# A transformer layer with routed experts on eight cores: own program for the last query tile, one-hot routing, paired roots, later reloads, earlier casts

## The edit

Four things. (1) In the projection the inverse roots go from GpSimd, one tile at a time, to VectorE, two tiles at a time; the key weights come in two halves; GpSimd issues all casts in a row once the value weights have come. (2) In attention the last four reloads of a shared block are issued 9 steps later. (3) The last query tile has a program of its own (tail_pe, tail_act, tail_dve, tail_sync): its four x tiles stay in SBUF with buffers of their own, all eight banks are used, ScalarE does the norm and half of the evacuations, and the gate is one Silu on ScalarE and one product on VectorE instead of Tanh and two products. (4) The table of tokens and weights is made by 32 fp32 matmuls of one-hot matrices that VectorE writes; scatters and the way through HBM go. The first expert block's gather and transposes come ahead of the end of the shared expert, the second gather ahead of most of the weight loads.

```diff
@@ proj_pool
-    def root(k):
-        ...
-    for k in range(32):
-        root(k)
-        if k % 2 == 1 and k // 2 < NCAST_S:
-            cast_shared(GP, E, S, k // 2)
+    GP.wait_ge(S["wv"], 16)
+    for k in range(NCAST_S):
+        cast_shared(GP, E, S, k)
     GP.wait_ge(S["castS"], 16 * NCAST_S)
     for k in range(NCAST_E):
         cast_expert(GP, E, S, k)
@@ proj_dve
+    def roots(k):
+        VE.tensor_scalar(E["NVP"][:], E["MVR"][:, i:i + 2, 1], EPS, None, ALU.add)
+        VE.drain()
+        rstd_columns(VE, E["NVP"][:], RS, E["NAP"][:])
+        VE.drain()
+        VE.scalar_tensor_tensor(out=E["NM"][:, k:k + 2], in0=E["MVR"][:, i:i + 2, 0], scalar=-1.0,
+                                in1=RS, op0=ALU.mult, op1=ALU.mult)
+        VE.drain().then_inc(S["st"], 1)
@@ attn_sync
         for i in range(4):
-            if tick == DT[52 + i] + 5:
+            if tick == DT[52 + i] + 14:
                 reload_y(f, 4 + i)
@@ tail_pe
+    for j in range(4):
+        project(j, 0)
+        project(j, 1)
+    transposes(0)
+    transposes(1)
+    router(0)
+    router(1)
+    transposes(2)
+    transposes(3)
+    router(2)
+    router(3)
+    for hc in range(16):
+        ...
+        if hc < 3:
+            TE.wait_ge(S["tg"], hc + 1)
+        else:
+            TE.wait_ge(S["hx"], hc - 2)
+        for k in range(2):
+            for dc in range(8):
+                mm = TE.matmul(PS[:, (2 * hc + k) % 6, :], W[:, dc, k, o:o + 128],
+                               E["XL2T"][:, dc, :], start=(dc == 0), stop=(dc == 7))
+            mm.then_inc(S["hw"], 1)
+        if hc == 2:
+            route_pe(nc, E, S)
+        if hc == 9:
+            TE.wait_ge(S["oh"], 1)
+            for i in range(32):
+                mm = TE.matmul(PS[:, 6, 0:2 * NB], E["OHA"][:, i, :],
+                               E["OHB"][:, i].rearrange("p w b -> p (w b)"),
+                               start=(i == 0), stop=(i == 31))
+            mm.then_inc(S["ohp"], 1)
+    ...
+            mm.then_inc(S["o2"], 1)
+            if i == 3:
+                expert_tokens(nc, E, S, 0)
@@ tail_dve
+    for _ in route_choose(nc, E, S):
+        pass
+    routing = itertools.chain(route_slots(nc, E, S), route_table(nc, E, S))
+    for hc in range(16):
+        VE.wait_ge(S["hs"], hc + 1)
+        VE.wait_ge(S["hw"], 2 * hc + 2)
+        VE.tensor_tensor(out=E["HT"][:, hc, :], in0=E[f"TH{hc % 2}"][:],
+                         in1=PS[:, (2 * hc + 1) % 6, :], op=ALU.mult).then_inc(S["hx"], 1)
+        if 2 <= hc < 8:
+            for _ in range(8):
+                next(routing, None)
+        if hc == 8:
+            for _ in routing:
+                pass
+        if hc == 9:
+            route_read(nc, E, S)
@@ experts_pool
-    for k in range(2):
-        for c in range(16):
-            if c % 8 == 0:
-                load13(0, 2 * k + c // 8)
-            GP.indirect_dma_start(
-                out=E["tokw"].rearrange("p (b w) -> (p b) w", w=2),
-                out_offset=off(ap=E["ROW"][:, k, c:c + 1], axis=0),
-                in_=E["TW"][:, k, c, :], in_offset=None).then_inc(S["tsc"], 16)
-    GP.wait_ge(S["tsc"], 16 * 32)
-    GP.dma_start(out=E["TOKW"].rearrange("p b w -> p (b w)"),
-                 in_=E["tokw"][:]).then_inc(S["tokw"], 16)
-    GP.wait_ge(S["tokw"], 16)
     GP.wait_ge(S["xst"], 16 * 16)
+    for c in range(4):
+        if c >= 1:
+            GP.wait_ge(S["hx"], 4 + 2 * c)
+        load13(0, c)
+    GP.wait_ge(S["tokw"], 1)
+    GP.wait_ge(S["pad"], 16)
     gather(0)
-    GP.wait_ge(S["unit"], 4 * NU)
+    for c in range(3):
+        load13(1, c)
+    GP.wait_ge(S["xt"], 1)
+    gather(1)
+    GP.wait_ge(S["o2"], 8)
     load2(0)
-    for c in range(4):
-        load13(1, c)
+    for j in range(4):
+        GP.wait_ge(S["of"][j], 16 * 2)
+    load13(1, 3)
+    load2(1)
     for b in range(4):
-        GP.wait_ge(S["out"][b], 16 * 8)
-    load2(1)
+        GP.wait_ge(S["out"][b], 16 * 6)
@@ experts_pe
-    TE.wait_ge(S["free"], 4 * NU)
-    tokens(0)
+    TE.wait_ge(S["y2"], 6)
```

More of the change, by code:

```diff
@@ L1 @@
+import itertools
 import numpy as np
@@ L217, in memory @@
     sb("QSAMP", [128, 8, 512], BF16, va + 58368)
-    at = up
+    sb("XYT", [128, 4, 1024], F32, va + 49152)
+    sb("XLT", [128, 4, 1024], F32, kf)
+    sb("X32T", [128, 4, 8, 128], F32, kf + 16384)
+    for i, at in enumerate((14176, 12128)):
+        sb(f"TH{i}", [128, 512], F32, at)
+    sb("OHA", [128, 32, 128], F32, va + 8192)
+    sb("OHB", [128, 32, 2, NB], F32, va + 24576)
+    sb("iota", [128, 128], F32, va + 66048)
+    at = va
     for name, shape, dt in (
@@ L265, in rstd_newton, with rstd_columns @@
         VE.tensor_tensor(out=Y, in0=Y, in1=A2, op=ALU.mult)
+def rstd_columns(VE, V, Y, A):
+    VE.tensor_scalar(Y.bitcast(I32), V.bitcast(I32), -0.5, 1597463007.0, ALU.mult, ALU.add)
+    for _ in range(3):
+        VE.drain()
+        VE.tensor_tensor(out=A, in0=Y, in1=Y, op=ALU.mult)
+        VE.drain()
+        VE.scalar_tensor_tensor(out=A, in0=A, scalar=-0.5, in1=V, op0=ALU.mult, op1=ALU.mult)
+        VE.drain()
+        VE.scalar_tensor_tensor(out=Y, in0=A, scalar=1.5, in1=Y, op0=ALU.add, op1=ALU.mult)
 def kq_index(s, k):
@@ L324, in proj_pool @@
     GP = nc.gpsimd
-    GP.dma_start(out=E["WK"][:], in_=E["d_wkT"].rearrange("(c p) e -> p c e", p=128)
-                 ).then_inc(S["wk"], 16)
+    for h in range(2):
+        GP.dma_start(out=E["WK"][:, :, 512 * h:512 * h + 512],
+                     in_=E["d_wkT"].rearrange("(c p) e -> p c e", p=128)[
+                         :, :, 512 * h:512 * h + 512]).then_inc(S[f"wk{h}"], 16)
     GP.dma_start(out=E["WQ"][:], in_=E["d_wqT"].rearrange("(c p) e -> p c e", p=128)
@@ L416, in proj_pe @@
         for p in range(8):
+            if s == 0 and p == 4:
+                TE.wait_ge(S["wk1"], 16)
             head_pair(s, p, E["WK"])
@@ L545, in values @@
                        ).then_inc(S["ve"], 1)
-    for k in range(4):
+    for k in range(0, 4, 2):
         stats(k)
+        stats(k + 1)
+        roots(k)
     for k in range(4):
         tokens(k)
-    for k in range(4, 8):
+    for k in range(4, 8, 2):
         stats(k)
+        stats(k + 1)
+        roots(k)
     m = 0
@@ L568, in proj_dve @@
                     stats(4 * s + 8 + (p - 5) // 2)
+                if p == 7:
+                    roots(4 * s + 8)
         if s == 7:
@@ L584, in proj_dve @@
                     stats(4 * s + 10 + p // 4)
+                if p == 5:
+                    roots(4 * s + 10)
         VE.memset(VA5[:, 4 * s:4 * s + 4, :, 64], 1.0)
@@ L593, in proj_dve @@
                     stats(4 * s + 9 + u // 2)
+                if u == 4:
+                    roots(4 * s + 10)
             if s == 7 and u == 4:
@@ L812, in attn_pe @@
     spread(31)
-    for _ in unit_pe(nc, E, S, 3):
-        pass
+    tail_pe(nc, E, S)
 def attn_act(nc, E, S):
@@ L843, in attn_act @@
                     tanh(t - 1, hc)
[L844 to L848, removed]
+    tail_act(nc, E, S)
 def attn_sync(nc, E, S):
@@ L946, in attn_sync @@
                 weights(r)
[L947 to L966, removed]
+    tail_sync(nc, E, S)
 def attn_dve(nc, E, S):
@@ L1214, in attn_dve, with bank_2, tail_sync, weights @@
[L1214 to L1217, removed]
+    tail_dve(nc, E, S)
+def bank_2(i):
+    return (4, 5, 0, 1, 2, 3, 4, 5)[i]
+def tail_sync(nc, E, S):
+    SY = nc.sync
+    r3 = E["d_x_kv"].rearrange("(r p) d -> r p d", p=128)
+    x3 = E["x2s"].rearrange("(r p) d -> r p d", p=128)
+    o3 = E["out_d"].rearrange("(r p) d -> r p d", p=128)
+    ws = E["wsb"].rearrange("(s p k) d -> s p (k d)", p=128, k=2)
+    def weights(k):
+        r = 42 + k
+        SY.dma_start(out=E["RING"][:, r % 3, :], in_=ws[k]).then_inc(S["ring"][r % 3], 16)
+    def rows(j):
+        SY.wait_ge(S["tn"], j + 1)
+        SY.dma_start(out=x3[12 + j], in_=E["XLT"][:, j, :]).then_inc(S["xst"], 16)
+    SY.wait_ge(S["pv"], 1024)
+    for j in range(4):
+        SY.dma_start(out=E["XYT"][:, j, :], in_=r3[12 + j]).then_inc(S["xr"][j], 16)
+    SY.dma_start(out=E["iota"][:], in_=E["d_iota"][:]).then_inc(S["io"], 16)
+    rows(0)
+    rows(1)
+    SY.wait_ge(S["to"], 8)
+    weights(3)
+    weights(4)
+    rows(2)
+    rows(3)
+    for k in range(5, 13):
+        SY.wait_ge(S["hw"], 4 * (k - 5) + 4)
+        weights(k)
+    SY.wait_ge(S["o2"], 4)
+    weights(13)
+    for i in range(8):
+        h, j = divmod(i, 4)
+        SY.wait_ge(S["y2"], i + 1)
+        SY.dma_start(out=o3[12 + j][:, 512 * h:512 * h + 512],
+                     in_=E["XYT"][:, j, 512 * h:512 * h + 512]).then_inc(S["of"][j], 16)
@@ new lines, in tail_pe, with weights, project, transposes @@
+def tail_pe(nc, E, S):
+    TE = nc.tensor
+    PS = E["PS"]
+    def weights(k):
+        r = 42 + k
+        TE.wait_ge(S["ring"][r % 3], 16 * (r // 3 + 1))
+        return E["RING"][:, r % 3, :]
+    def project(j, h):
+        for c in range(8):
```

(183 more changed lines are left out.)

140 lines of the change are left out of this document (38 added, 102 removed), and 3 rows, old and new, of the table at.

## What the kernel has to compute

```python
x = L0_attn_x                                   # (4, 4096, 1024) fp32
# attention: 16 heads of 64, no mask, over all 4096 tokens of a sequence
x = x + attn(layernorm(x))      # attn ends in: heads @ w_o.T + b_o + layernorm(x)
# ffn on y = layernorm(x): 8 experts, top 2, hidden 2048, and one shared expert
logits = y @ Wr / 32;  idx = top2(logits + rb);  w = softmax(logits[idx])
out  = sum over the two experts e:  w_e * ((y @ W1[e]) * silu(y @ W3[e])) @ W2[e]
out += ((y @ Ws1) * silu(y @ Ws3)) @ Ws2
x = x + y + out
```

## Where the time went without the edit

| What | Value |
|---|---|
| time of the profiled execution | 3055.76 us |
| its span (slowest core, core 3) | 3054.2 us |
| spans of the eight cores | 3007.8 to 3054.2 us |
| busy share of PE, DVE, ACT, POOL | 87%, 31%, 46%, 17% |
| chain that ended last | PE 77%, DMA 7%, issue 6%, DVE 5% |
| key, query, value weights: issue to landing | 25.5, 38.7, 49.4 us |
| PE busy in 0 to 80 us, 80 to 160 us | 2.02, 46.89 us |
| PE busy in 2000 to 2060 us, 2060 to 2120 us | 34.32, 23.14 us |

### One profiled run, no edit

The page is one execution under the profiler, slowest core; times in us unless marked ns, Lnnn a source line. Parts: engine busy times, 40 slices in busy tenths (PEclk is TensorE's granted clock), DMA queues, the critical chain, the costliest instruction groups (busy, mean ns, idle before and its releaser), DMA issues.

```text
span 3054.2 us, 39786 instructions; the slowest of 8 cores (3007.8 to 3054.2 us)
## 1 busy us (share of the span) xinstructions
PE 2644.1 (87%) x12764; PEld 1068.9 (35%) x12764; DVE 941.9 (31%) x1578; ACT 1401.8 (46%) x1485; POOL 516.9 (17%) x846
## 2 busy tenths in 40 slices
PE   0599988999999889998899987855989989989997
PEld 0244332222333223332233322412444444434443
DVE  0233751242533225332253324511212112211121
ACT  0233329999788777887778873100111111111111
POOL 1323300000000000000000000132333333333331
PEclk9899999999999989999999998867999999999999
DMA  8455367666978888788321122557284293284261
GB/s 142 99 123 125 84 107 143 114 114 114 168 141 149 150 170 167 138 149 150 111 101 44 45 99 97 171 170 239 35 323 74 32 361 39 36 294 96 35 198 31
DMA packets 94483, 395.23 MB, mean 129 GB/s; under 512 B 36512, under 2 KB 45120, under 8 KB 76672
## 3 DMA queue, kind: packets, MB, share of 16 engines
q0 software_dynamic: 54384, 265.75, 42.8%
q1 hardware_dynamic: 38080, 126.41, 13.5%
q10 hardware_dynamic: 1824, 0.53, 0.1%
HBM read 852.05 MB, written 165.75 MB: 333 GB/s over the span
## 4 chain that ended last, share of the span: by engine, by line
PE 77%; DMA 7%; issue 6%; DVE 5%; DVEq 2%; POOLq 1%; POOL 0%; ACT 0%; SPq 0%; ACTq 0%
PE PS L748 18%; PE PS L734 10%; PE PS L1509 9%; PE PS L1530 8%; PE PS L1524 8%; PE PS L703 7%; PE PS L382 5%; DMA XBG<-x2s,TOKW 4%; PE PS L716 3%; PE PS L394 3%; PE PS L646 2%; DMA RING<-wsb 1%; DMA out<-YB 1%; PE PS L1503 1%; DVEq L984 1%
## 5 line engine op out<-in xcount | busy, mean ns | idle before, releaser
L837 ACT ACTIVATE PT<-PS,NEGG 128x1024 bf16<-128x1024 f32 x1024 | 1111.2, 1127 | 277.3 <-PE PS L736 213.2
L748 PE MATMUL PS<-PT,VA 128*65 128x512 bf16 x2048 | 647.9, 399 | 31.1 <-DVE RL L978 30.2
L1573 ACT ACTIVATE SILH<-PS 128x512 bf16<-128x512 f32 x156 | 93.1, 597 | 816.0 <-PE PS L1524 728.7
L734 PE MATMUL PS<-QF,KF 64*128 64x512 bf16 x1024 | 398.9, 390 | 21.5 <-ACT PT L837 7.8
L736 PE MATMUL PS<-QF,KF 64*128 64x512 bf16 x1024 | 402.1, 393 | 0.0
L1509 PE MATMUL PS<-W2S,HTB 128*128 128x512 bf16 x1248 | 288.4, 385 | 29.3 <-DVE HTB L1596 29.3
L703 PE MATMUL PS<-XL2T,RING 128*128 128x512 bf16 x1024 | 288.7, 387 | 28.1 <-issue 27.8
L1524 PE MATMUL PS<-W13S,XBT 128*128 128x512 bf16 x1248 | 296.1, 380 | 1.1 <-DVE XBT L1588 1.1
L1530 PE MATMUL PS<-W13S,XBT 128*128 128x512 bf16 x1248 | 294.8, 379 | 0.0
L1605 DVE TENSOR_TENSOR SILH<-PS,SILH 128x512 bf16<-128x512 f32 x156 | 107.9, 692 | 598.3 <-PE PS L1530 533.8
L1410 POOL DMA_INDIRECT W13S<-w13b,IDX x156 | 156.4, 1002 | 727.2 <-DVEq L1383 511.8
(11 more groups left out here) (160 smaller groups left out, 2273.3 us busy)
## 6 DMA issues: line engine op xcount, KB each, us to landing
w13b<-w13f POOLq DMA_DIRECT2D x64, 1024.0 KB, 10.0
RING<-wsb SPq DMA_DIRECT2D x56, 1024.0 KB, 6.7
w2b<-w2f POOLq DMA_DIRECT2D x32, 1024.0 KB, 11.3
XT<-x_kv SPq DMA_DIRECT2D x32, 512.0 KB, 5.0
wsb<-wsf POOLq DMA_DIRECT2D x14, 1024.0 KB, 9.3
XY<-x_kv SPq DMA_DIRECT2D x16, 512.0 KB, 9.9
yscr<-XY SPq DMA_DIRECT2D x16, 512.0 KB, 6.7
x2s<-XL SPq DMA_DIRECT2D x16, 512.0 KB, 4.7
```

The source lines that it names most:

```text
L734: TE.matmul(PS[:, b, :], E["KF"][0:64, p, 128 * j:128 * j + 128], E["QF"][0:64, P % 2, :], start=True, stop=True, tile_position=(0, 0))
L748: mm = TE.matmul(PS[0:65, 4 + a, :], E["VA"][:, j, o:o + 65], E["PT"][:, g % 3, 512 * a:512 * a + 512], start=(j == 0), stop=(j == 31))
L837: AC.activation(E["PT"][:, g % 3, :], PS[:, 2 * (g % 2):2 * (g % 2) + 2, :].rearrange("p a q -> p (a q)"), AF.Exp, bias=E["NEGG"][:, P:P + ...
```

## Measured

The edit saved 5.1% of the run time.

The changed kernel takes 2905.27 us (median of 10 runs), beside 3056.31 us of the kernel before (10 runs): ratio 0.9486, 95% interval 0.9467 to 0.9506, so 151 us less. On that core 153.9 us are gone. PE's busy time is what it was, 2645.5 us against 2644.1, now 91% of the span instead of 87%: what went are waits. (In the chain a q behind a name is that engine's sequencer, which hands it its instructions.)

The account below looks back on a forecast made before the run. TensorE was taken to bound most of the kernel but to wait at three places: 3054 - 70 (start) - 25 (middle) - 73 (tail) = 2886 us; predicted 2888 us, range 2850 to 2945.

Parts of the forecast that it names:

- 168 us (70 + 25 + 73): Savings forecast before attention (70 us), in attention (25 us) and from last projection to expert block 1 (73 us).
- The start: Projection: roots on VectorE let values start near 72 us instead of 154.25; net 70 us saved.
- some 45 us of cold and warm TensorE: Projection: TensorE time that keys and queries need after the key weights land at about 27 us, before values start.
- I give back 12 us: After the first values: 12 us lost to back-to-back casts on the DMA engines and pair roots on VectorE.
- The middle: Attention: of 40.1 us waiting for shared blocks' last weight slice, later reloads and earlier-ending casts return about 25 us.
- The tail: Last projection to expert block 1: about 165 us instead of 238, 73 us saved by one-hot tables and earlier gathers.
- the 42.87 us wait for the second gather: Before expert block 1: this wait should go, with the second gather moved ahead of most weight loads.
- 108 us of work for TensorE: After the last projection: 256 + 128 + 72 long matmuls, about 100 us, plus one-hot fp32 matmuls, about 8 us.
- The expert blocks stayed: The block stage after expert block 1 begins was forecast to stay as it was.
- The forecast's other side: Projection and tail: casts starve x tiles, one-hot work stalls gate products; about 20 us lost, 3074 us; slower: 0.015.

## Looking back

### Why the sum came out 17 us too low

The prediction was 2888 us with a range of 2850 to 2945; measured were 2905. It saw a saving of 168 us (70 + 25 + 73) where 151 came. The main cause of the gain is waits of TensorE taken away at the two ends of attention: 62.6 us before it and 76.0 us after it, of 153.9 us on the slowest core. As means over the eight cores these are 54.6 and 69.5 us, of 151.0.

**The start: the cause right, the amount given back too small.** The prediction said that GpSimd's roots stood until the value weights had come, and that with the roots on VectorE keys would start near 27 us and values near 72 us instead of 154. They started at 24.8 and 70.1 us. With the roots back on GpSimd and the casts between them, values came at 153.3 us and the kernel took 2969 us instead of 2905; with only the casts made to wait for the roots, and these left on VectorE, values came at 71.0 us. So it is the roots on GpSimd, which stood behind that engine's own DMAs.

The 72 us were met in part by luck. The prediction gave keys and queries "some 45 us of cold and warm TensorE", and 45.3 us went by; but TensorE was busy for only 34.3 of them. It waited 6.3 us for the query weights, which landed at 54.1 us, 50.5 us after their issue instead of 38.7 as in the kernel before. Then 64 matmuls on the query weights ran for 15.8 us straight up to the first values. So in this trace the landing of these weights, and no longer the roots, sets when values start; why they land later no run tried.

The step that missed is "I give back 12 us for later stages that meet back-to-back casts on the DMA engines and for the pair roots on VectorE": 21.4 us went back, at least 16.6 of them by the roots. In this stretch TensorE also computes samples, scores of every fourth query against some keys, and may start one only when VectorE has taken the maximum of the last. Four pairs of roots stand between these maxima on VectorE; each held TensorE for 3.5 to 3.7 us, and after each TensorE ran some 3.5 us at a clock of 0.51 to 0.60. The waits on those maxima grew from 17.0 to 29.5 us, and the eight matmuls behind each of the four took 3.40, 2.96, 3.56 and 3.36 us instead of 1.90: 12.5 and 5.7 us, together 18.2. Without the Newton steps of these pairs attention began 16.5 us earlier. The casts are not the cause: with the casts made to wait for the roots the DMA engines were busy for 0.36 of the 80 us around these four waits instead of 0.77, and attention began no earlier (400.3 against 398.9 us).

The two levels agree with the Trainium skill, page "TensorE: Matmul & The Clock Gate", section "Part 1: The HAM clock gate", which tells of a clock gate that passes half of the pulses of 2.4 GHz when TensorE has been idle; the granted clock was 0.51 behind a wait of 3.5 us in which TensorE had no matmul, and 1.00 again behind that.

For chained VectorE operations the Trainium skill, page "VectorE: DVE Perf Modes", section "Rules for kernel authors", says "Minimize op *count*". This trace agrees: a root operation on two columns lasted 0.16 us and the next began 0.24 us after it, where operations on one column in the kernel before's norm of the last query tile lasted 0.15 to 0.22 us. So pairing the tiles should cost about half of what single roots on VectorE would; that is an estimate from these durations, and no run tried single roots there. What is left is still in TensorE's way.

**The middle: the step "should return about 25 us" was too large; it returned 13.5 on the slowest core and 20.6 as the mean of the eight.** On the slowest core TensorE waited 40.1 us for the last weight slice of the shared blocks before, 24.3 us after. The prediction took most of the 40.1 us as the work of queue order and of casts. But the slice is issued when its buffer comes free, about when it is needed, and some 5 us of wait stay even where no cast runs (6.9 us before and 5.1 us after at the third place, long after the last cast). The casts ended at 1321 us instead of 1455 (last issue), and the second wait fell from 16.1 to 6.9 us; with the casts made to wait for the roots again it was 11.4 us. The first, where casts still run, fell from 17.2 to 12.3 us, and was 17.4 us with the reloads issued early (9.0 and 12.6 us in two other runs with the changed kernel's attention).

One core can't tell casts from reloads, since two profiles of the same attention code differ by 6 us on it, but the median over the eight cores does, roughly. Attention took 1422.8 us before and 1402.8 us after. It took 1409.8 us with the reloads alone put back, and with the later reloads kept and the casts later it took 1412.3 us (casts tied to the roots) and 1413.1 us (the whole start put back, last cast at 1457 us as before). Kernels with the same attention code gave 1402.8, 1401.3 and 1407.2 us, and 1422.8 and 1426.4 us. So both parts counted, each with some 7 to 13 us; this is an estimate from one profile of each run.

**The tail: the total right (163.4 us where 165 were forecast), by other terms.** The prediction let the 42.87 us wait for the second gather vanish, and it did. From the projection to the gate products took 34.4 us instead of 49.0; the gate products up to the second product 74.0 instead of 97.3, of which the one-hot matmuls are 7.1 us (8 forecast); the second product 39.4 instead of 38.2; and from its end to the second product of expert block 0 15.7 instead of 54.8 us. That last piece is worth 39 us. With the second gather put back behind the weight loads the tail took 20.5 us longer. In the kernel before, the same gather moved forward alone brought block 1's second product forward by 23 us and no more, since then the third gather waited 35.3 us behind the loads. The rest probably goes with the loads of the first two blocks starting before the shared expert ends (14 of their 24 MB instead of 8), which no run tried by itself.

That the total held is luck in part. The forecast had 108 us of work for TensorE (100 and the one-hot matmuls) and left 57 us unnamed. TensorE was in fact busy for 146.7 of the 163.4 us: the forecast left out the first expert block's gate products (15.2 us), the router's matmuls and the fp32 transposes (9.2 and 5.6 us) and the clock, 0.91 over this stretch. One wait is new: TensorE stood 8.8 us for the first weight slice of the second product, whose load took 15.5 us while the DMA engines were full (a DMA share of 1.01 from 1898 to 1914 us); that it was the expert weights that slowed it is likely and not tried. The wait inside the second product was there before (6.5 us, now 5.9).

**The expert blocks stayed**, as said: 933.1 and 931.3 us.

The forecast's other side, casts that starve the x tiles and one-hot work that stalls the gate, didn't come: TensorE waited 0.4 us on VectorE in all gate products.

### What to carry to other kernels

- Short work moved to an idle-looking engine should be placed by the chain that passes through that engine. VectorE was busy 31% of the span before, yet in the one stretch where TensorE needs VectorE's maxima, 2.1 us of Newton steps cost 4.1 us a pair (16.5 us for four), partly because TensorE then ran at the lower clock.
- Moving one DMA ahead in a queue can move the wait to the next one behind the same bytes: in the kernel before it brought 23 us of a wait of 42.87 us. That it pays in full when the bytes too are started earlier, under other work, is how the changed kernel reads; no run tried that alone. Read how many bytes have to pass before the queue is quiet.
- When a load is issued only once its buffer comes free, part of its wait is its own flight. Here at least 5 us of each wait stayed in every run. Leave that part out of a forecast's gain.

### What the runs showed of the hardware

GpSimd's small operations stood until its own DMAs had landed, wherever a drain stood between the two and the DMA was still under way. In the kernel before (timeline, start us, us, instruction, idle before it):

```profile
63.20 0.64 POOL L304 DMA_DIRECT2D wsb<-wsf  x1 [0.76 <-issue]
...
76.59 0.20 POOL L338 TENSOR_SCALAR RS<-NV 128x1 int32<-128x1 int32 x1 [12.45 <-issue]
...
86.42 0.61 POOL L304 DMA_DIRECT2D wsb<-wsf  x1 [0.63 <-issue]
...
99.51 0.20 POOL L338 TENSOR_SCALAR RS<-NV 128x1 int32<-128x1 int32 x1 [8.34 <-issue]
```

These two casts took 13.2 and 12.9 us from issue to landing, so they landed at 76.4 and 99.3 us, and the root went on 0.2 us after each. The next three casts, of 9.8, 12.0 and 9.2 us, show the same to within 0.3 us. At the start the root went on at 53.25 us, where the value weights had landed at 3.6 + 49.4 = 53.0 us. In the run with the roots put back on GpSimd it went on at 54.34 us, with the landing at 54.0. Whether the drain waits for the data or for the making of descriptors that lasts as long, these traces don't tell.
